# Adapter numbers read straight from DRAM, and the first part of W loaded in two halves around the gathers

**Profiler page.** One profiled execution on the slowest core, in us unless ns is written; L12 is line 12 of the kernel. 1 busy time (PEld: TensorE's weight loads), 2 busy tenths in 40 slices (PEclk: granted clock), 3 DMA queues, 4 the chain that ended last, 5 costly groups with the idle time before them and its releaser, 6 DMA issues.

```text
span 246.2 us, 2878 instructions
## 1 busy us (share of the span) xinstructions
PE 237.9 (97%) x1107; PEld 102.0 (41%) x1107; DVE 123.0 (50%) x252; ACT 32.8 (13%) x64; POOL 22.6 (9%) x49
## 2 busy tenths in 40 slices
PE   7999999999999999999999999899989999999993
PEld 3433653333543444444343533343334344344441
DVE  0100040000536273395583980986198669659984
ACT  1300002230200400101300104300430010010000
POOL 2000020000001000100020030012001201101000
PEclk9999999999999999999999999999999999999999
DMA  5999999999999999989999999967887994833996
GB/s 204 359 402 418 416 422 418 419 422 415 421 420 423 423 419 386 426 334 307 381 346 421 425 421 428 383 284 285 328 329 298 331 391 174 362 149 165 383 390 259
DMA packets 15680, 88.57 MB, mean 360 GB/s; under 512 B 2162, under 2 KB 4594, under 8 KB 5682
## 3 DMA queue, kind: packets, MB, share of 16 engines
q1 hardware_dynamic: 10226, 58.14, 59.2%
q0 software_dynamic: 4128, 29.62, 29.5%
q10 hardware_dynamic: 1312, 0.62, 0.9%
HBM read 54.82 MB, written 33.55 MB: 359 GB/s over the span
## 4 chain that ended last, share of the span: by engine, by line
PE 84%; DMA 12%; SPq 1%; ACT 0%; DVE 0%; issue 0%; DVEq 0%
PE out_ps L652 32%; PE g_ps L593 17%; PE g_ps L652 14%; DMA m_sb<-WT 10%; PE bx_ps L621 10%; PE out_ps L607 3%; PE out_ps L602 3%; PE tok_ps L629 3%; PE tok_ps L667 2%; PE bx_ps L635 1%; DMA m_sb<-A 1%; SPq L221 1%; ACT m_sb L399 0%; DMA ids_sb<-ids 0%; PE g_ps L602 0%; PE g_ps L607 0%
## 5 line engine op out<-in xcount | busy, mean ns | idle before, releaser
L652 PE MATMUL out_ps<-zt_sb,m_sb 128*128 128x512 f32 x176 | 82.2, 599 | 1.6 <-ACT m_sb L399 1.6
L545 DVE SCALAR_TENSOR_TENSOR x_sb<-out_ps,bias_sb,x_sb 128x512 f32<-128x512 f32 x78 | 57.3, 748 | 28.6 <-PE out_ps L652 23.6
L593 PE MATMUL g_ps<-m_sb,a_sb 128*128 128x512 f32 x128 | 57.8, 598 | 0.9 <-DMA m_sb<-WT 0.9
L652 PEld LDWEIGHTS out_ps<-zt_sb,m_sb 128*128 128x128 f32 x176 | 32.2, 190 | 42.9 <-issue 36.7
L652 PE MATMUL g_ps<-zt_sb,m_sb 128*128 128x512 f32 x78 | 37.4, 594 | 0.0
L593 PEld LDWEIGHTS g_ps<-m_sb,a_sb 128*128 128x128 f32 x128 | 23.5, 190 | 30.2 <-issue 27.0
L545 DVE SCALAR_TENSOR_TENSOR x_sb<-g_ps,bias_sb,x_sb 128x512 f32<-128x512 f32 x33 | 24.4, 748 | 10.0 <-PE g_ps L652 7.7
L621 PE MATMUL bx_ps<-x_sb,b_sb 128*32 128x512 f32 x224 | 26.0, 595 | 0.0
L360 POOL DMA_DIRECT2D out<-x_sb x24 | 12.8, 532 | 105.5 <-DVE x_sb L545 105.5
L652 PEld LDWEIGHTS g_ps<-zt_sb,m_sb 128*128 128x128 f32 x78 | 14.6, 190 | 17.2 <-issue 15.5
L399 ACT ACTIVATE m_sb<-out_ps 128x512 f32<-128x512 f32 x28 | 14.5, 603 | 28.5 <-PE out_ps L607 28.5
(11 more groups left out here) (75 smaller groups left out, 96.6 us busy)
## 6 DMA issues: line engine op xcount, KB each, us to landing
x_sb<-xT SPq DMA_DIRECT2D x28, 1024.0 KB, 12.4
out<-x_sb POOLq DMA_DIRECT2D x24, 1024.0 KB, 9.0
m_sb<-WT SPq DMA_DIRECT2D x16, 1024.0 KB, 13.3
out<-x_sb SPq DMA_DIRECT2D x7, 512.0 KB, 4.0
m_sb<-xT SPq DMA_DIRECT2D x3, 1024.0 KB, 14.7
out<-m_sb POOLq DMA_DIRECT2D x3, 1024.0 KB, 8.4
m_sb<-EgT SPq DMA_DIRECT2D x1, 1088.0 KB, 13.6
be_sb<-BeT SPq DMA_DIRECT2D x1, 1024.0 KB, 11.7
```

The lines of the kernel that those rows point to most:

```text
L545: dve.scalar_tensor_tensor(out=x, in0=out_bank[OUT_BANK[n]][:, :], scalar=bias_sb[:, c:c + 1], in1=x, op0=ALU.add, op1=ALU.add).then_inc(o ...
L593: mm = pe.matmul(g_ps[q % 2][:, :], a_sb[:, c, :, :].rearrange("p b r -> p (b r)"), w_ring[:, s, i, :], start=(c == 0), stop=(c == CH - 1))
L652: pe.matmul(out_bank[OUT_BANK[n]][:, :], m_sb[:, b // STRIPS, c // QC, b % STRIPS, (c % QC) * P:(c % QC + 1) * P], zt_sb[:, b % Z_SLOTS, : ...
```

**Starting point.**

| | us |
|---|---|
| median of 3 runs | 246.86 (246.39 to 247.22) |
| the profiled execution, its own time | 247.85 |
| its span in the trace | 246.2 |
| TensorE matmul busy | 237.9 (97%) |
| VectorE busy | 123.0 (50%) |
| ScalarE busy | 32.8 (13%) |
| GpSimd busy | 22.6 (9%) |
| TensorE's share of the chain that ended last | 84% |
| DMA's share of that chain | 12% |

**Task.**

```python
# x: (8, 512, 2048); ids: (8,), numbers of 0..63
def cond(x, A, B, ids):                       # A (64, 2048, 16), B (64, 16, 2048)
    Bx = einsum('bni,bri->bnr', x, B[ids])
    return einsum('bnr,bor->bno', Bx, A[ids])

def ffn(x, W_base, b_base, W_gate, A, B):     # 8 experts, rank 16, top 2
    result = einsum('bnd,od->bno', x, W_base) + b_base
    probs = softmax(einsum('bnd,ed->bne', x, W_gate))
    top_p, top_i = top_k(probs, 2)
    top_p = top_p / sum(top_p)
    route_w = sum(one_hot(top_i, 8) * top_p[..., None], axis=-2)
    h = einsum('bnd,erd->bner', x, A)
    return result + einsum('bner,eor->bno', h * route_w[..., None], B)

out = x + ffn(cond(x, cond_A, cond_B, ids), W_base, b_base, W_gate, ffn_A, ffn_B)
```

**Patch.** The three engines that gather read the adapter numbers from DRAM into registers; the copy in SBUF, its load and the waits for it are gone. SyncE reads all eight numbers once, and the later loads of B use those registers and no longer read a register each. The first part of W is issued as two halves of 512 KB: the first ahead of SyncE's register reads and gathers, the second behind its gathers. The wait of the other parts of W for the first gather is gone. The first four matmuls wait for the first half, and then for the second half ahead of the third chunk. There are five warm-up matmuls in place of seven.

```diff
--- before.py
+++ after.py
@@ -33,7 +33,7 @@
 B_SLOTS = 2
 Z_SLOTS = 3
 SP_STORES = 4
-WARM_UP = 7
+WARM_UP = 5
 SP_GATHERS, ACT_GATHERS, POOL_GATHERS = (0, 1, 2), (3, 4, 5), (6, 7)
 
 
@@ -133,7 +133,6 @@
         warm_act = sb("warm_act", [P, 1])
         g_sb = sb("g_sb", [P, QUARTERS, QW])
         bias_sb = sb("bias_sb", [P, CH])
-        ids_sb = sb("ids_sb", [1, BATCH], I32)
         fold_raw = sb("fold_raw", [P, ROUNDS, P], BF16)
         fold_sb = sb("fold_sb", [P, ROUNDS, P])
         mask_sb = sb("mask_sb", [P, 2, RANK])
@@ -170,9 +169,7 @@
         head_ps = heads_ps.rearrange("p (b h) -> p b h", b=BATCH)
         hold_ps = tok_ps[:, 0:SUB * HOLD].rearrange("p (s h) -> p s h", s=SUB)
 
-        ids_loaded = sem("ids_loaded")
         a_loaded = sem("a_loaded")
-        a_first = sem("a_first")
         a_pooled = sem("a_pooled")
         be_loaded = sem("be_loaded")
         eg_loaded = sem("eg_loaded")
@@ -182,6 +179,7 @@
         b_ready = sem("b_ready")
         a_dve = sem("a_dve")
         a_act = sem("a_act")
+        w_first = sem("w_first")
         w_loaded = [sem(f"w_loaded{i}") for i in range(QUARTERS)]
         x_loaded = [sem(f"x_loaded{i}") for i in range(ALL_SLOTS)]
         x_stored = [sem(f"x_stored{i}") for i in range(ALL_SLOTS)]
@@ -218,9 +216,9 @@
 
         def load_ids(eng, batches):
 
-            _, values = nc.values_load_multi_w_load_instructions(ids_sb[0:1, batches[0]:batches[-1] + 1], engines=[eng.engine],
+            _, values = nc.values_load_multi_w_load_instructions(ids[0:1, batches[0]:batches[-1] + 1], engines=[eng.engine],
                                                                  min_val=0, max_val=A.shape[0] - 1)
-            return zip(batches, values)
+            return dict(zip(batches, values))
 
         def gather_a(eng, b, index, loaded):
             p = place(b)
@@ -238,28 +236,26 @@
 
         @block.sync
         def _(sp):
-            sp.dma_start(ids_sb[:, :], ids).then_inc(ids_loaded, 16)
+
+            sp.dma_start(w_ring[:, 0, 0:QC // 2, :], WT[0, 0, :, 0:QC // 2]).then_inc(w_first, 16)
+            number = load_ids(sp, range(BATCH))
+            for b in SP_GATHERS:
+                gather_a(sp, b, number[b], a_loaded)
+            sp.dma_start(w_ring[:, 0, QC // 2:QC, :], WT[0, 0, :, QC // 2:QC]).then_inc(w_loaded[0], 16)
 
             def load_w(q, s):
                 if q > 0:
                     sp.wait_ge(w_used, (q - 1) * QUARTERS + s + 1)
                 sp.dma_start(w_ring[:, s, :, :], WT[q, s]).then_inc(w_loaded[s], 16)
 
-            load_w(0, 0)
-            sp.wait_ge(ids_loaded, 16)
-            for b, index in load_ids(sp, SP_GATHERS):
-                gather_a(sp, b, index, a_first if b == SP_GATHERS[0] else a_loaded)
-
-            sp.wait_ge(a_first, 16)
             for s in range(1, QUARTERS):
                 load_w(0, s)
 
             def load_b(b):
                 slot = b % B_SLOTS
-                index = sp.value_load(ids_sb[0:1, b:b + 1], min_val=0, max_val=B.shape[0] - 1)
                 if b >= B_SLOTS:
                     sp.wait_ge(b_ready, b - B_SLOTS + 1)
-                sp.dma_start(b_raw[:, slot:slot + 1, :, :], B[bass.ds(index, 1)].rearrange("a p c r -> p a c r")).then_inc(b_loaded[slot], 16)
+                sp.dma_start(b_raw[:, slot:slot + 1, :, :], B[bass.ds(number[b], 1)].rearrange("a p c r -> p a c r")).then_inc(b_loaded[slot], 16)
 
             def load_x(b, q):
                 sp.dma_start(x_at[X_SLOT[b, q]], xT[b, q]).then_inc(x_loaded[X_SLOT[b, q]], 16)
@@ -327,8 +323,7 @@
 
         @block.gpsimd
         def _(pool):
-            pool.wait_ge(ids_loaded, 16)
-            for b, index in load_ids(pool, POOL_GATHERS):
+            for b, index in load_ids(pool, POOL_GATHERS).items():
                 gather_a(pool, b, index, a_pooled)
 
             pool.wait_ge(consts_loaded, 16 * N_CONSTS)
@@ -364,15 +359,13 @@
 
         @block.scalar
         def _(act):
-            act.wait_ge(ids_loaded, 16)
-            for b, index in load_ids(act, ACT_GATHERS):
+            for b, index in load_ids(act, ACT_GATHERS).items():
                 gather_a(act, b, index, a_loaded)
 
             act.wait_ge(warm_ready, 1)
             act.activation(warm_act[:, :], z_sb[:, 0, 0, 0:1], ACT.Copy)
 
-            act.wait_ge(a_first, 16)
-            act.wait_ge(a_loaded, 16 * (BATCH - len(POOL_GATHERS) - 1))
+            act.wait_ge(a_loaded, 16 * (BATCH - len(POOL_GATHERS)))
             act.wait_ge(a_pooled, 16 * len(POOL_GATHERS))
             for s in (1, 3):
                 pack_a(s * QC, (s + 1) * QC, lambda o, i: act.activation(o, i, ACT.Copy)).then_inc(a_act, 1)
@@ -451,8 +444,7 @@
         def _(dve):
             for t in range(SUB):
                 dve.memset(z_sb[:, t, :, :], 0.0).then_inc(warm_ready, 1)
-            dve.wait_ge(a_first, 16)
-            dve.wait_ge(a_loaded, 16 * (BATCH - len(POOL_GATHERS) - 1))
+            dve.wait_ge(a_loaded, 16 * (BATCH - len(POOL_GATHERS)))
             dve.wait_ge(a_pooled, 16 * len(POOL_GATHERS))
             pack_a(0, 1, dve.tensor_copy).then_inc(a_dve, 1)
             pack_a(1, QC, dve.tensor_copy).then_inc(a_dve, 1)
@@ -581,7 +573,7 @@
             def multiply_w(q, s):
                 if q >= 2 and s == 0:
                     pe.wait_ge(g_ready, q - 1)
-                pe.wait_ge(w_loaded[s], 16 * (q + 1))
+                pe.wait_ge(w_first if q == s == 0 else w_loaded[s], 16 * (q + 1))
                 if q == 0 and s % 2:
                     pe.wait_ge(a_act, s // 2 + 1)
                 elif q == 0:
@@ -590,6 +582,8 @@
                     c = s * QC + i
                     if q == 0 and c == 1:
                         pe.wait_ge(a_dve, 2)
+                    if q == 0 and c == QC // 2:
+                        pe.wait_ge(w_loaded[0], 16)
                     mm = pe.matmul(g_ps[q % 2][:, :], a_sb[:, c, :, :].rearrange("p b r -> p (b r)"), w_ring[:, s, i, :], start=(c == 0), stop=(c == CH - 1))
                 mm.then_inc(w_used, 1)
```

**After the run.** The edit cost 1.5% of the run time.

The changed kernel takes 250.75 us (median of 4 runs, 250.71 to 251.28) beside 246.81 us (246.39 to 247.22) for the kernel before: a ratio of 1.0149, with a 95% interval of 1.0113 to 1.0185. It is slower by 3.9 us. The profiled execution took 250.71 us with a span of 249.1 us. That of the kernel before took 247.85 us, more than any of its four measured runs, so the two spans differ by 2.9 us only. Two of the later experiments had disturbed runs (a lower clock, a time some per cent longer), which the ratios leave out: one of six with the copy and seven warm-ups put back (253.32 us), and two of four with the old wait dropped alone, which leaves 250.62 and 251.91 us, while its profile is of a disturbed one.

The account below looks back on a forecast made before the run. The prediction took the stream of W loads, through one landing at 66.88 us, to bound the kernel. An earlier stream start gave 246.86 - 0.5 = about 246.4 us, range 245.4 to 247.3.

Parts of the forecast that it names:

- the end moves with the stream of loads: Chain of waits to the end: the end moves only with the landing of a W load, at 66.88 us.
- TensorE's start counts for little: Kernel head: TensorE starts 1.5 us earlier, but 1.0 us of it becomes a longer wait before the matmuls at 67.01 us.
- a backlog: Loads of W: one released at 48.65 us landed at 66.88 us, 18.23 us for 1024 KB, queued behind other loads.
- the limit: Matmuls at 67.01 us: they wait for the W load landed at 66.88 us and run on to the end from there.
- the first step, the gathers' time: Kernel head: gathers share the engines with 512 KB of W instead of 1024 KB; adapters packed about 1.4 us before 9.34 us.
- the unlikely ends: Head: long DRAM register reads on SyncE, queues dry, gathers 2 us later; about 248.0 us; chance of slower 0.12.
- I give that 0.5 us: Stream of W loads: first issue at about 0.88 us instead of 1.28, other parts not held until 7.01 us; gain 0.5 us.
- The 512 KB were reckoned to last 1.4 us: Head, first half of W: 512 KB lasts 1.4 us at 374 GB/s, then queues run dry if register reads are long.
- the dropped wait as a gain: Head: SyncE no longer holds W's other parts until 7.01 us; counted within the 0.5 us for the stream's start.

**Why the prediction was wrong.**

The forecast was 246.4 us with a range to 247.3, and faster or the same in 88 of 100; measured were 250.75 us beside 246.81, a ratio of 1.0149 (interval 1.0113 to 1.0185).

**The main cause.** The kernel's first 12 us fill the DMA engines too little. The adapter numbers come later out of DRAM than out of SBUF, so the gathers are issued 1.1 to 2.5 us later (on SyncE at 6.44 us instead of 3.94), and ahead of them stands half as much of W. From 3 to 6 us the engines move 82 GB/s instead of 374, until 12 us 2.02 MB instead of 3.33; at the 420 GB/s of the windows behind that is, as an estimate, 3.1 us of the 3.9. The reads from DRAM alone, put into the old kernel, cost 2.4 us (249.51 beside 247.07 us). The new order of the loads costs about as much without them: with the copy in SBUF put back and the rest of the change kept the kernel took 249.57 us beside 247.07. The two costs together exceed the 3.9 us; that both open the same gap is the likely reason, but no run isolates it.

**What the bytes do not explain.** The missing bytes are not the whole account of the other kernels. In the profile with the old wait alone dropped only 0.15 MB were missing at 12 us, 0.4 us of the stream, and the kernel was slower by 1.3%. With the copy alone put back, with the first part of W whole, and with the wait alone put back, TensorE never stopped for W: it began on W at 11.55 to 11.78 us instead of 10.01, and its first 40 passes (20 matmuls) took 19.0 to 19.5 us instead of 17.4, at a clock that had fallen while it waited for the adapters. So the late adapters are a second way to the loss, and these three kernels lost about as much by it (249.57 to 250.13 us).

**Right in part: the end moves with the stream of loads.** The prediction said that TensorE's start counts for little, because the loads of W stand in a backlog. That held as far as TensorE waits for W later on, 0.9 us in the kernel before: with five warm-ups alone TensorE began on W 0.6 us later, these waits went, and the kernel took 246.84 us beside 247.60. Beyond that a late start reaches the end. In the changed kernel TensorE began 1.5 us later and then stopped 2.1 us for W before 29 us; the 0.51 us that it had waited at 67.01 us, where the prediction saw the limit, were gone. The other direction is not cleanly shown: with only SyncE's three numbers read ahead of the gathers the adapters were packed 0.9 us earlier than in the changed kernel, and it took 250.42 us, but there the five postponed reads made a later part of W go out 1.7 us later.

**Wrong: the first step, the gathers' time.** "The adapters should be packed about 1.4 us before today's 9.34 us" took the issue of the gathers as unchanged and counted only the smaller W beside them: it put the cost of the reads from DRAM at nothing. They were packed at 11.16 us, because the gathers were issued 1.1 to 2.5 us later; once issued they landed in 2.1 to 3.6 us instead of 2.9 to 4.3, so the smaller W beside them gave 0.7 us for the slowest, where the prediction counted 1.4. The prediction had no row for a read from DRAM and put it among the unlikely ends. That end, a read long enough to run the queues dry, is what happened: the mechanism was named, with 2 us of lateness (2.5 on SyncE) and 248.0 us (250.75), at a chance of 0.12.

**Wrong: "I give that 0.5 us" for the stream's earlier start.** The first W load did move to 0.88 us, but the stream is a sum of bytes, and it lost 1.31 MB by 12 us. The 512 KB were reckoned to last 1.4 us without asking whether the gathers' first data comes before they end. The data of gathers issued as early as the old kernel's begins over a microsecond after their issue: with the copy and the wait put back, gathers issued at 3.87 to 3.95 us and 512 KB ahead, the engines stood nearly empty from 4.4 to 5.4 us. The size of the first part of W was the cover of that gap; halving it is what separates 250.27 us from 246.84 us (ratios to the kernel before of 1.0119 and 0.9967) in two kernels that are otherwise alike. In the profiled executions the first had moved 0.94 MB less by 12 us, 2.2 us of the stream, and packed the adapters 2.0 us later.

**Wrong: the dropped wait as a gain.** The old kernel held W's other parts until a gather had landed, and I counted the release as part of the gain. With the wait alone dropped the kernel was slower by 1.3% (0.6 to 2.0%): one gather of 128 KB took 7.7 us to land, with 3072 KB of W in work beside it, instead of at most 4.3 (5.1 in the kernel that differs in the warm-up alone). The Trainium skill's page "DMA: Bandwidth & Descriptors", in its section "Queues, rings and completion order", says that each DMA engine takes turns between queues, a packet at a time. The trace fits, without proving it: the slowed gather was on ScalarE's queue, whose rows of 1 KB took turns with W's of 8 KB. In the changed kernel itself this costs little: its gathers landed in 2.1 to 3.6 us, and with the wait put back it took 250.13 us, within the spread. Nor does the wait protect by itself: with W's first part halved and the wait kept, a gather took 7.2 us.

**The shorter warm-up is no cause.** Alone it gave a ratio of 0.9967 (0.9934 to 1.0001). In the changed kernel the granted clock was 1.00 in every window of the profile until 24 us. It matters in kernels between the two: with five warm-ups and a longer wait for the adapters the clock fell there. With seven warm-ups in place of five, the copy put back in both, it stayed up, but TensorE waited for W instead, and the time stayed (249.92 and 249.57 us).

**What stays open.** How the loss divides between the reads and the order inside the changed kernel: undoing the reads gives back 1.2 us, undoing the halving 1.15 us, undoing the dropped wait 0.6 us by the medians, but the intervals of all these ratios overlap, and in the profile of each of the three TensorE lost 1.6 to 2.1 us to a fallen clock, which the changed kernel did not. So they do not divide the loss. Why the slowest gather varies so much between runs of one order (5.3 and 6.4 us in two kernels that differ in the warm-up alone) was not followed up. A kernel with the numbers read from DRAM by ScalarE and GpSimd alone was not tried.

**What to carry to other kernels.**

When a kernel is bound by one long stream of loads, price a change at the head in bytes moved by a fixed time and, beside it, by when the last small input is there; the later of the two sets the end. Look for the first slice in which the DMA engines would stand empty: in these kernels a microsecond or more from the issue of a load to its data had to be covered by work that was already queued. A small transfer on which everything waits is best issued before the bulk and protected from it; in the old order a wait that looked like a loss was worth 1.3%. A copy of a few numbers through SBUF can be cheaper than reading them from DRAM: here one load of 1.19 us and a read of 0.7 to 0.9 us on each engine, against 2.9 to 3.3 us of reads on each of the three engines.

**What the runs showed of the hardware that was not expected.**

- A read of registers from DRAM took a pointer read of 0.85 to 2.34 us and a read of the numbers of 1.01 to 2.90 us; from SBUF a single read took 0.71 to 0.91 us. The number of values changed little: ScalarE's three took 2.47 us and SyncE's eight 1.23 us, with 0.25 us of register work for each behind it. The Trainium skill's page "DMA: Bandwidth & Descriptors", section "Latency and other measured facts", gives about 600 ns as the floor of such a read; the shortest here was 0.71 us.
- Issued behind the first four parts of W, such a pair took 2.75 and 5.06 us.
- After the warm-up TensorE stood idle for 3.90 us with the copy put back and came back at 1.2 GHz (granted clock 0.50 from 12 to 15 us); after 3.59 us, with the copy and the wait put back, it came back at 2.4 GHz (1.00); after 3.33 us, with the wait alone put back, the clock was 0.60. So the length of the idle stretch alone does not decide. What does isn't settled by these runs. The first 40 passes on W took 19.10, 17.95 and 19.48 us in the three.
